# Two-layer attention kernel: the second layer's attention starts four ticks into a step and runs over into the next one

**Trace summary.** How to read it: one execution, slowest core, us unless ns; L and a number is a source line. 1 busy time by engine, 2 the same in 40 slices (tenths; PEclk the granted TensorE clock), 3 DMA queues, 4 the chain that set the end, 5 groups by cost and what they waited for, 6 DMA issues and landing times.

```text
span 1183.4 us, 26035 instructions
## 1 busy us (share of the span) xinstructions
PE 985.6 (83%) x8388; PEld 659.5 (56%) x8388; DVE 1019.6 (86%) x3185; ACT 756.6 (64%) x1690; POOL 744.4 (63%) x1126
## 2 busy tenths in 40 slices
PE   4657788889889898888988898988989898888874
PEld 2335465655656565665656565565656556555642
DVE  3899898999989898998989899898989999996333
ACT  2555567576757667585766767575666768575641
POOL 2735654675757767675857657585775767575551
PEclk9778899999999999999999999999999999999997
DMA  6500000001001000100001000100000010000000
GB/s 207 162 12 29 17 30 18 17 14 37 14 21 30 21 17 17 34 14 24 27 21 30 12 27 14 37 14 22 30 21 17 18 34 14 8 27 8 13 8 7
DMA packets 25983, 33.84 MB, mean 29 GB/s; under 512 B 3538, under 2 KB 23290, under 8 KB 25850
## 3 DMA queue, kind: packets, MB, share of 16 engines
q1 hardware_dynamic: 25850, 32.18, 9.1%
HBM read 22.98 MB, written 1.64 MB: 21 GB/s over the span
## 4 chain that ended last, share of the span: by engine, by line
PE 39%; DVE 28%; issue 14%; ACT 9%; POOL 8%; DMA 1%; SPq 0%; POOLq 0%; DVEq 0%; ACTq 0%; another core or an unknown queue 0%
DVE V L1125 11%; PE PA L441 11%; DVE R L1146 10%; PE PB L441 7%; PE TB L488 6%; PE S L441 5%; PE C L441 4%; PE S0a L441 3%; DVE nb L1055 2%; ACT XE L872 2%; POOL WT L1229 2%; PE S0b L441 2%; ACT E L910 2%; POOL XN L1198 2%; POOL rstd L1194 1%
## 5 line engine op out<-in xcount | busy, mean ns | idle before, releaser
L1146 DVE MATCH_REPLACE8 R<-V,R 128x361 f32<-128x361 f32 (+1 forms) x624 | 318.4, 516 | 0.0
L1125 DVE MAX8 V<-R 128x8 f32<-128x361 f32 (+1 forms) x624 | 300.0, 517 | 2.5
L764 ACT ACTIVATE PT<-TB 128x384 f32<-128x384 f32 (+1 forms) x416 | 198.8, 478 | 127.0 <-PE TB L488 125.7
L1229 POOL TENSOR_TENSOR WT<-E,ER 128x361 f32<-128x361 f32 (+1 forms) x208 | 199.0, 958 | 102.5 <-ACT ER L795 101.8
L441 PE MATMUL S<-K,QB 128*128 128x361 f32 (+1 forms) x424 | 169.9, 489 | 6.4 <-POOL K L1273 3.0
L1055 DVE TENSOR_REDUCE nb<-S 128x1 f32<-128x361 f32 (+1 forms) x196 | 101.2, 516 | 69.6 <-PE S L441 69.5
L488 PE MATMUL TB<-ident_sb,WT 128*128 128x128 f32 (+1 forms) x624 | 107.3, 282 | 36.4 <-POOL WT L1229 25.1
L1243 POOL TENSOR_SCALAR nb<-V 128x1 f32<-128x1 f32 (+1 forms) x208 | 37.7, 190 | 138.1 <-DVE V L1125 120.4
L795 ACT ACTIVATE ER<-R,nb 128x361 f32<-128x361 f32 (+1 forms) x208 | 122.5, 592 | 2.3 <-DVE R L1146 2.3
L935 ACT ACTIVATE E<-S,nb 128x361 f32<-128x361 f32 (+1 forms) x196 | 110.5, 564 | 15.4 <-DVE nb L1055 12.1
L488 PE MATMUL TB<-ident_sb,E 128*128 128x128 f32 (+1 forms) x624 | 107.7, 282 | 10.2 <-ACT E L935 4.2
(11 more groups left out here) (170 smaller groups left out, 2182.7 us busy)
## 6 DMA issues: line engine op xcount, KB each, us to landing
ctxT<-in_ctxT SPq DMA_DIRECT2D x32, 361.0 KB, 3.2
KS<-KP SPq DMA_DIRECT2D x32, 180.5 KB, 2.2
PT<-in_w_up SPq DMA_DIRECT2D x4, 704.0 KB, 6.1
PT<-in_w_down SPq DMA_DIRECT2D x8, 256.0 KB, 4.0
Xin<-in_x SPq DMA_DIRECT2D x16, 100.0 KB
QR<-QR SPq DMA_DIRECT2D x32, 50.0 KB, 1.8
out<-X SPq DMA_DIRECT2D x16, 100.0 KB
PT<-in_w_down SPq DMA_DIRECT2D x8, 96.0 KB, 4.1
```

Of the source, the lines that this page charges most:

```text
L764: last = nc.scalar.activation(dst, src, func if bias is None else ACT.Identity, **({} if bias is None else {"bias": bias}))
L1125: ins = nc.vector.max(out=V8[0:n, q, r, :], in_=src)
L1146: ins = nc.vector.match_replace(out=r_of(t)[0:n, :], in_to_replace=V8[0:n, q, r, :], in_values=src, imm_value=GONE)
L1229: nc.gpsimd.tensor_tensor(WT[q][0:n, 0:KEYS], E[ebuf(b, t)][0:n, :], ER[q][0:n, :], ALU.subtract).then_inc(w0_ready, 1)
```

**Timings so far.**

| | before |
|---|---|
| median of 3 runs | 1184.26 us (1181.93 to 1185.48) |
| profiled execution: own time / span | 1185.82 us / 1183.4 us |
| PE busy | 985.6 us (83%) |
| DVE busy | 1019.6 us (86%) |
| ACT busy | 756.6 us (64%) |
| POOL busy | 744.4 us (63%) |
| granted TensorE clock, mean | 0.958 of full speed |
| DVE waits, row maximum (L1055) for PE's scores in S | 69.5 us in 55 waits |
| DVE waits, X4 addition (L1018) for PE's product in PB | 21.1 us in 16 waits |

**Computes.**

```python
x = x + L0_xattn(layernorm(x), ctx)   # 16 heads of 16; top 32 of 361 scores, softmax over them
x = x + L0_ffn(layernorm(x))          # 8 experts of width 352, top 2, in bfloat16; a shared expert in float32
x = x + L1_xattn(layernorm(x), ctx)   # below
x = x + L1_ffn(layernorm(x))          # one 256x256 product on values rounded to a 6-bit grid
...
Q = (q @ W_q.T).reshape(B, T_q, N_HEADS, D_K).transpose(0, 2, 1, 3)
K = (k @ W_k.T).reshape(B, T_k, N_HEADS, D_K).transpose(0, 2, 1, 3)
V = (v @ W_v.T).reshape(B, T_k, N_HEADS, D_K).transpose(0, 2, 1, 3)
Q = apply_rope(Q, cos_q, sin_q)
K = apply_rope(K, cos_k, sin_k)
attn = softmax(Q @ K.T / sqrt(16))
out = (attn @ V) @ W_o.T
```

**Modification.** The second attention of a batch starts at tick 4 (`SECOND`) of the step of lag 2; its tile 12 has its scores made at tick 0 of the step of lag 3. Its row maxima, exponentials, transposes and products with the values move with it. The last two batches (`alone`) keep the use of two score banks. `K1` has two buffers and is written at tick 17 of `mid`; the query rotation moves from tick 26 to tick 1 of the following step, `QB1` is written at ticks 2 and 3. The expert ticks, the norms and the tail move as the diff shows. The arithmetic is the same.

```diff
+SECOND = 4
-        K1 = sb("K1", [P, KC, KEYS])
+        K1 = [sb(f"K1_{q}", [P, KC, KEYS]) for q in (0, 1)]
...
+        def second(k, first):
+
+            t, lag = (k - first) // 2, 2
+            if t < 0:
+                t, lag = t + TICKS // 2, 3
+            return (t, lag) if (k - first) % 2 == 0 and t < NT else None
+        def s1_of(k):
+            return second(k, SECOND)
+        def e1_of(k):
+            return second(k, SECOND + 1)
         def pt1_of(k):
-            return k // 2 - 1 if k % 2 == 0 and 0 < k // 2 <= NT else None
+            return second(k, SECOND + 2)
+        def alone(b):
+            return b.off + 2 >= BATCH
...
-        GRID = {14: range(0, 3), 15: range(3, 5), 16: range(5, 7), 18: range(7, 10)}
-        FIRST_UP = 15
-        DOWNS = {17: (0,), 18: (1,), 19: (2,), 20: (3, 4)}
+        GRID = {18: range(0, 3), 19: range(3, 5), 20: range(5, 7), 22: range(7, 10)}
+        FIRST_UP = 16
+        DOWNS = {18: (0,), 19: (1,), 20: (2,), 21: (3, 4)}
...
@@ TensorE, mid @@
                     if k == 0:
-                        values(A, PA, st, "v1_0", "wv1", 0, ctxT1).then_inc(A.full, 1)
+                        keys(A, PA, st, "k1a", "wk1", 0, ctxT1).then_inc(A.full, 1)
                     if k == 1:
-                        keys(B, PB, st, "k1a", "wk1", 0, ctxT1).then_inc(B.full, 1)
+                        keys(B, PB, st, "k1b", "wk1", 1, ctxT1).then_inc(B.full, 1)
...
                     if k == 7:
-                        keys(A, PA, st, "k1b", "wk1", 1, ctxT1).then_inc(A.full, 1)
+                        values(A, PA, st, "v1_0", "wv1", 0, ctxT1).then_inc(A.full, 1)
...
-                    if k in (14, 15):        # transposes of the routed inputs (xeT0, xeT1)
+                    if k in (15, 16):
...
-                    if k == 13:              # v1_2
+                    if k == 14:
...
-                    if k == 23:              # xn2T
+                    if k == 26:
...
-                    if k == 24:              # q1
+                    if k == 27:
@@ TensorE, tail @@
-                    if k == 1:               # turn_back
+                    if k == 5:
-                    if k == 3:               # cx1T
+                    if k == 7:
-                    if k == 4:               # out1
+                    if k == 8:
...
-                    if k == 25:              # xqT
+                    if k == 24:
-                    if k == 26:              # ff
+                    if k == 25:
@@ VectorE @@
-                    if h == 42:              # X2 = experts + X1; its statistics at h 43 and 44 become h 45 and 46
+                    if h == 44:
...
-                    if h == 53:              # X4 = ff + X3
+                    if h == 54:
...
-                if att1 and h % 4 == 3 and h // 4 < NT:
-                    t = h // 4
+                at = e1_of(h // 2) if h % 2 else None
+                b1 = st.batch(at[1]) if at else None
@@ GpSimd @@
-                        if k == 11:          # KP times the cosines
+                        if k == 6:
...
-                        if k == 26:
-                            gp.wait_ge(q1_swapped, mid.n(32, 32))
...
-                            for h in range(KC):
-                                by_head(QB1, h, QR[:, 0, h, :], qb1_ready)
-                                nc.gpsimd.tensor_tensor(K1[:, h, :], KP[:, h, :], KS[:, h, :], ALU.add).then_inc(k1_ready, 1)
...
+                        if k == 17:
+                            wait(gp, s1_full, mid.n(NT, -NT))
+                            linked(marks["k"])
+                            for h in range(KC):
+                                nc.gpsimd.tensor_tensor(K1[mid.par][:, h, :], KP[:, h, :], KS[:, h, :], ALU.add).then_inc(k1_ready, 1)
-                        if k == 22:
+                        if k == 24:
                             layer_norm(mid, X2[mid.par][:, :], 2)
+                    if att1:
+                        if k == 1:
+                            gp.wait_ge(q1_swapped, att1.n(32, 32))
...
+                        if k in (2, 3):
+                            h = k - 2
+                            wait(gp, s1_full, att1.n(NT, 0 if h else SEAM + 1 - NT))
+                            linked(marks["q"])
+                            by_head(QB1, h, QR[:, 0, h, :], qb1_ready)
```

More of the change, by code:

```diff
@@ L194, in attention_ffn_kernel @@
         H2 = sb("H2", [P, NE * NHC, TOK], BF16)
-        WQW = [x.rearrange("p c k -> p (c k)")[:, 0:KC * DM] for x in (KP[:, :, :], KS[:, :, :], K1[:, :, :])]
+        WQW = [x.rearrange("p c k -> p (c k)")[:, 0:KC * DM] for x in (KP[:, :, :], KS[:, :, :], K1[1][:, :, :])]
         WQW.append(H2[:, :, :].rearrange("p c n -> p (c n)")[:, 0:2 * KC * DM].bitcast(F32))
@@ L257, in attention_ffn_kernel @@
                 plan_t.append((("pt0", pt0_of(k)[0]), pt0_of(k)[1]))
-            if pt1_of(k) is not None:
-                plan_t.append((("pt1", pt1_of(k)), 2))
+            if pt1_of(k):
+                plan_t.append((("pt1", pt1_of(k)[0]), pt1_of(k)[1]))
         A = Bank(sem("bank_a_full"), sem("bank_a_read"), plan_a)
@@ L288, in nb0_of, with s1_bank @@
             return nb0[0:rows_of(t), turn(t):turn(t) + 1]
-        def s1_bank(st, t):
-            return S1 if st.batch(0) or t % 2 == 0 else S0[0]
+        def s1_bank(b, t):
+            return S0[0] if alone(b) and t % 2 else S1
         def alt(b, t):
@@ L377, in step @@
                     sp.dma_start(ctxT[:], a["ctxT"][b.off].rearrange("(c p) n -> p c n", p=P)).then_inc(ctx_loaded, 16)
+                if st.batch(1):
+                    A.wait_read(sp, st, "k1a")
+                    settle()
+                    B.wait_read(sp, st, "k1b")
+                    for d in (0, 1):
+                        sp.dma_start(KS[d:P:2, :, :], KP[1 - d:P:2, :, :]).then_inc(k1_swapped, 16)
+                if b:
                     wait(sp, x1_ready, b.n(1, -1))
@@ L402, in step @@
                                 sp.dma_start(stage_down[0:HCH[2][1], e, 2, :], src[e, 2 * P:HID]).then_inc(moe_staged, 16)
[L403 to L409, removed]
                 b = st.batch(0)
@@ L545, in weighted0, with weighted1, second_weighted @@
                     weighted(b, t, C0, PT0, V0, c0_full, [QUAD0_OF[t]] if t in QUAD0_OF else [], QUADS0)
-            def weighted1(st, t):
-                b = st.batch(2)
+            def weighted1(st, k):
+                for late in (0, 1):
+                    at = second(k, SECOND + 3 + late)
+                    b = st.batch(at[1]) if at else None
+                    if b and alone(b) == bool(late):
+                        second_weighted(st, b, at[0])
+            def second_weighted(st, b, t):
                 if b:
@@ L563, in scores1 @@
                     pe.wait_ge(k1_ready, b.n(KC, 2 if t else 1))
-                if st.batch(0):
+                if not alone(b):
                     wait(pe, e1_ready, b.n(NT, t))
@@ L567, in scores1 @@
                     wait(pe, e1_ready, b.n(NT, max(t - 1, 0)))
-                    if t == 1 and st.batch(1):
+                    if t == 1:
                         pe.wait_ge(e0_ready, NT * BATCH)
-                scores(s1_bank(st, t), QB1, K1, t).then_inc(s1_full, 1)
+                scores(s1_bank(b, t), QB1, K1[b.par], t).then_inc(s1_full, 1)
             def expert_up(st, u):
@@ L656, in work @@
                         transposed(B, PB, st, "xn0T", XN[0])
+                        values(A, PA, st, "v0_1", "wv0", 1, ctxT).then_inc(A.full, 1)
                     if k == 12:
@@ L663, in work @@
                 if mid:
-                    if k in (14, 15):
-                        half = k - 14
+                    if k in (15, 16):
+                        half = k - 15
                         bank, ps = ((A, PA), (B, PB))[half]
@@ L733, in step @@
                         expert_up(st, k - FIRST_UP + 1)
[L734 to L738, removed]
+                    b1 = st.batch(s1_of(k)[1]) if s1_of(k) else None
+                    if b1 and alone(b1):
+                        scores1(st, b1, s1_of(k)[0])
+                    if k % 2 == 0:
+                        weighted1(st, k)
                     if pt0_of(k):
                         transposes0(st, k)
[L741 to L748, removed]
+                    if pt1_of(k) and st.batch(pt1_of(k)[1]):
+                        t, b = pt1_of(k)[0], st.batch(pt1_of(k)[1])
+                        pe.wait_ge(e1_ready, b.n(NT, t + 1))
+                        transposes(st, ("pt1", t), E1[alt(b, t)], rows_of(t))
+                    if k % 2 == 1:
+                        weighted1(st, k)
                     if k == LAST_AT:
                         weighted0(st, k)
-                    elif att1 and k % 2 == 0 and k // 2 < NT and att0:
-                        scores1(st, k // 2)
+                    if b1 and not alone(b1):
+                        scores1(st, b1, s1_of(k)[0])
             pe.wait_ge(zeroed, N_ZEROED)
```

(90 more changed lines are left out.)

32 lines of the change are left out of this document (13 added, 19 removed).

**Effect.** Run time went down by 2.4%.

| | before | after |
|---|---|---|
| median of 6 runs | 1183.84 us (1181.93 to 1185.48) | 1155.74 us (1152.14 to 1158.31) |
| profiled execution: own time / span | 1185.82 / 1183.4 us | 1158.25 / 1156.5 us |
| PE, DVE busy | 985.6, 1019.6 us | 969.7, 1014.6 us |
| granted TensorE clock, mean | 0.958 | 0.952 |

The changed kernel is faster: ratio 0.9764, 95% interval 0.9744 to 0.9785.

The account below looks back on a forecast made before the run. DVE's work was taken to set the step where fed. Half of 4.4 us of waits, less new waits, plus half a moved maximum: some 2.1 us over fourteen steps, about 29 us; 1184 - 29 = 1155 us, 8 in 10 between 1132 and 1184.

Parts of the forecast that it names:

- DVE's idle time in the last group: Last group of a step: DVE works only 5.23 of 8.70 us, waiting 2.11 us for tile 12's scores, 0.93 for last product.
- The shift: Around the last group: the change gives the chain from POOL's norm to PE's query projection more ticks, projection last; no separate size.
- Half of the 4.4 us: Last group and expert ticks: half of DVE's 4.4 us of waits a step expected back, less new waits of PE's order.
- half a moved maximum: One row maximum of 0.53 us moves from the full first group to the last; about half of it is won.
- the 4.4 us: DVE's waits a step: 2.11 us for tile 12's scores, 0.93 for the last product, 1.37 for scores in expert ticks.
- The new waits: Waits that PE's changed order would add, to be taken off the half of 4.4 us; no size given.
- Gain from experts a tick later: Expert ticks: DVE waits 1.37 us for scores there; starting the experts a tick later should win part of it.
- PE too full in the second and third groups: Rival: PE delivers scores late there, 1 us a step more than is won, giving 1198 us; slower had chance 0.12.
- The tail's output projection: Third group, PE busy 10.16 of 11.00 us: it is given this projection, which was said to leave the first group.
- Fill and drain within 3 us: Start and end of the kernel: both keep their chains, so their times stay within some 3 us.

**Why the prediction was right, and where its terms were off.**

The prediction was 1155 us, 29 us under before; measured are 1155.74 us, and 28.1 us. A step is spoken of here in seven groups of four ticks, cut by DVE's searches; the last has one tile to search instead of two.

- **DVE's idle time in the last group is where the gain lies: right.** The main cause of the measured outcome is the order of PE's work there, with the room that the moved attention gives it. Before, PE stood 1.50 us for POOL's norm with the query projection, tile 12's scores and the last product behind it, and DVE waited for the scores and for the product: 2.11 and 0.93 us in one of the seven steps in which the clock fell there, 0.60 and 1.28 us in five of the other six. The changed kernel has the last product earlier and the projection behind the scores; its last group takes 6.40 us instead of 8.60 us. With the norm's transposes and the projection put back one tick alone the kernel took 1209.65 us, with the last product put back alone 1172.29 us, with both 1231.33 us. In summed traces the last groups gave 20.5 of the 30.9 us won in the steps.
- **The shift was treated as a way to give the projection chain more ticks: right, and it proved a condition.** The same two orders in the kernel before, without the shift, shorten the last group to 5.42 us but lengthen the first from 8.85 to 11.50 us: 1200.92 us, slower than before. POOL made the queries and keys of the next batch in one run behind the late projection, and they came too late. In the placements tried, neither the orders nor the shift gains alone; which part of the shift gives the room (the later attention, or keys made earlier into a second buffer) was not tried.
- **"Half of the 4.4 us" plus half a moved maximum, 2.1 us a step: near in sum, not in parts, and so in part luck.** The steps gave 30.9 us over 14, 2.2 us each: 1.8 us less idle time of DVE and 0.4 us less work. The 4.4 us were read from a step in which the clock had fallen to 0.80; in a step at full clock the same three waits are 3.25 us (0.60, 1.28 and 1.37 us). That the clock no longer falls in the last group is about 8 us of the gain, which the sum held only in so far as it started from such a step. "Half" had no row behind it. The new waits came as 0.46 us in the first group and 0.63 us in the third. A loss of 1.15 us a step in the fourth group, where a copy of DVE is held up by POOL (1.62 us instead of 0.14 us), was in no term, nor was its counterpart, a hold of 1.26 us that left the third group.
- **Gain from experts a tick later, part of the 4.4 us: wrong.** With the experts back at their old ticks the kernel takes 1154.34 us, the same. DVE's wait of 1.37 us there did go, but not by that. The traces show two things that may have done it, and neither was tried: PE's product with the values (0.71 us) no longer stands ahead of these scores, and DVE comes to them later, by the 1.15 us of the fourth group.
- **PE too full in the second and third groups: did not come.** They took 10.02 and 10.46 us instead of 10.30 and 10.93 us, and PE was busy 9.38 of 10.50 us in a third group, where it had been 10.16 of 11.00 us. DVE's new wait of 0.63 us for scores in the third is all that came of it. The tail's output projection did move to the third group (at 806.3 us; the group starts at 805.9), but it came from the start of the second (at 552.1 us; the group starts at 551.7), not from the first.
- **Fill and drain within 3 us: each was off, the two together were not.** Before the steady steps 3.2 us were won, in the drain 7.2 us lost. The guess that POOL's rounding caused most of the loss fell: with the rounding on DVE the kernel took 1160.14 us. In the traces the first four score tiles of the last batch take 4.2 us longer: 1.8 us are the previous batch's last product with the values and the wait behind it, 2.4 us the same work at a granted clock of 0.50.

**What to carry to other kernels.**

On an engine that works in program order, look for the task that waits for another engine and count what stands behind it: here one tick of the transposes and the projection was worth 54 us, more than the whole change, part of it through falls of the clock. Before moving such a task later, follow its product to the next user; the same move without room there made the kernel 17 us slower. A gain measured in steady steps should be held against the drain, where the same order can cost.

The Trainium skill, TensorE: Matmul & The Clock Gate, section "Step-by-step: what each phase is for", says that matmuls stay in program order and only weight loads are pulled ahead. The traces agree for the matmuls: with the transposes and the projection put back, PE is idle for 2.65 us ahead of the transposes while the scores behind them are due.

**What the runs showed of the hardware.**

**Small DVE operations held by POOL.** In the fourth group of the kernel after, DVE's copy of 100x2 values takes 1.62 us, where the same copy took 0.14 us before. Timeline of DVE, then of POOL, kernel after:

```profile
817.32 1.62 DVE L1115 COPY gkeys<-gtop 100x2 f32<-100x2 f32 x1
```

```profile
817.19 1.73 POOL L1283 TENSOR_TENSOR KS<-KS,rope_s_sb 128x722 f32<-128x722 f32 x1
```

They end together, at 818.94 and 818.92 us. Before the change another small one was held, 1.41 us (774.23 to 775.64) beside POOL's 1.72 us multiplication of KP (to 775.61); after it takes 0.15 us:

```profile
774.23 1.41 DVE L1083 TENSOR_SCALAR gsc<-gexp 100x8 f32<-100x8 f32 x1
```

So the moved rotation took this cost from the third group (1.26 us of its change) to the fourth (1.48 us). The Trainium skill, SBUF — State Buffer, section "Who interferes with whom", says that such copies and tensor_scalar operations of DVE can need the ports that it shares with GpSimd, and that the second to issue is blocked until the first ends. The ends of these rows agree.

**The clock after a wait.** Before the change the granted clock fell to 0.50 for some 3.4 us within two microseconds of the end of a PE wait of 1.50 us for POOL's norm; yet in another step of the same trace PE waited 1.51 us at the same place and the last group stayed at 1.00. With the projection put back one tick PE waited 2.65 us there, and nine of thirteen last groups stayed at 1.00; in the other four the wait was 2.67 or 2.68 us. With the last product put back as well it waited 2.68 us and the clock fell in all thirteen. The length of one wait does not tell; what does was not tried.
